# Filler transposes on TensorE in the waiting places at the head of an attention-plus-experts kernel

**Trace summary.** One profiled execution on the slowest core, in us unless ns is written; L12 is line 12 of the kernel. 1 busy time (PEld: TensorE's weight loads), 2 busy tenths in 40 slices (PEclk: granted clock), 3 DMA queues, 4 the chain that ended last, 5 costly groups with the idle time before them and its releaser, 6 DMA issues.

```text
span 265.7 us, 7755 instructions
## 1 busy us (share of the span) xinstructions
PE 246.9 (93%) x3015; PEld 112.8 (42%) x3029; DVE 218.5 (82%) x312; ACT 215.5 (81%) x518; POOL 124.1 (47%) x255
## 2 busy tenths in 40 slices
PE   6857999899899998999999899999999999999996
PEld 5423455444343323334333344355434423553474
DVE  3945999989999999999999889999989978631342
ACT  1799999997888888898979699765768887899821
POOL 7485758986854661170711845543105205424310
PEclk9999999999999999999999999999999999999999
DMA  7656235051120205000067000230112010233024
GB/s 230 208 115 124 63 72 120 9 126 43 26 62 7 60 7 47 19 9 4 12 111 243 21 5 6 43 22 20 27 43 60 9 23 0 47 97 84 20 41 140
DMA packets 43859, 16.11 MB, mean 61 GB/s; under 512 B 38064, under 2 KB 43312, under 8 KB 43824
## 3 DMA queue, kind: packets, MB, share of 16 engines
q1 hardware_dynamic: 43136, 14.84, 24.2%
q10 hardware_dynamic: 688, 0.79, 0.9%
HBM read 4.46 MB, written 2.10 MB: 25 GB/s over the span
## 4 chain that ended last, share of the span: by engine, by line
PE 58%; DVE 12%; ACT 7%; POOL 6%; DMA 6%; issue 6%; SPq 3%; ACTq 0%; POOLq 0%; DVEq 0%
PE ps L822 20%; PE ps L803 10%; DVE PM L664 9%; PE ps L785 7%; PE ps L861 5%; PE ps L842 4%; ACT PR L551 3%; PE ps L859 3%; SPq L346 2%; PE ps L758 2%; DMA STACKS<-MT 2%; PE ps L831 2%; PE ps L779 2%; POOL PR L459 2%; DMA STACKS<-MIXED 1%
## 5 line engine op out<-in xcount | busy, mean ns | idle before, releaser
L551 ACT ACTIVATE PR<-ps 128x512 f32<-128x512 f32 (+1 forms) x320 | 154.5, 575 | 21.5 <-PE ps L803 20.9
L664 DVE TENSOR_REDUCE PM<-ps 128x2 f32<-128x1024 f32 (+2 forms) x144 | 161.1, 1160 | 12.6 <-PE ps L785 10.9
L822 PE MATMUL ps<-PR,VA 128*32 128x512 f32 (+3 forms) x768 | 75.8, 494 | 0.6 <-POOL PR L459 0.2
L459 POOL TENSOR_SCALAR_AFFINE_SELECT PR<-PR 128x512 f32<-128x512 f32 x64 | 39.8, 638 | 66.3 <-ACT PR L551 66.2
L803 PE MATMUL ps<-STACKS 64*64 64x512 f16 (+3 forms) x768 | 67.3, 332 | 3.2 <-DMA STACKS<-MT 1.7
L785 PE MATMUL ps<-STACKS 64*64 64x512 f16 (+7 forms) x768 | 55.2, 319 | 0.9 <-ACT PR L551 0.5
L803 PEld LDWEIGHTS ps<-STACKS 64*64 64x64 f16 x768 | 27.1, 105 | 38.7 <-ACT PR L551 19.2
L822 PEld LDWEIGHTS ps<-PR,VA 128*32 128x32 f32 x768 | 18.1, 108 | 29.7 <-issue 25.0
L785 PEld LDWEIGHTS ps<-STACKS 64*64 64x64 f16 x768 | 20.9, 106 | 18.3 <-issue 6.3
L474 POOL TENSOR_TENSOR HB<-MIXED,GATE 128x512 bf16<-128x512 f32 x16 | 16.6, 1042 | 22.5 <-DVE MIXED L716 15.6
L758 PE MATMUL ps<-WP,XT 128*128 128x392 f32 x64 | 24.5, 510 | 2.3 <-ACT XT L497 2.3
(11 more groups left out here) (93 smaller groups left out, 248.8 us busy)
## 6 DMA issues: line engine op xcount, KB each, us to landing
X<-x SPq DMA_DIRECT2D x8, 256.0 KB, 6.3
out<-X SPq DMA_DIRECT2D x16, 128.0 KB, 1.8
MIXED<-w SPq DMA_DIRECT2D x3, 512.0 KB, 4.6
STACKS<-MT SPq DMA_DIRECT2D x64, 2.0 KB
WP<-w_proj ACTq DMA_DIRECT2D x1, 392.0 KB, 4.3
WO<-wo ACTq DMA_DIRECT2D x1, 256.0 KB, 6.5
STACKS<-MIXED SPq DMA_TRANSPOSE x16, 3.3
MT<-MPW SPq DMA_TRANSPOSE x16, 2.5
```

What stands on the lines that cost most here:

```text
L459: mask = g.affine_select(out=blk, in_=blk, compare_op=ALU.is_ge, fill=0.0, base=0, pattern=[[0, GRP], [1, P]], channel_multiplier=-1)
L551: a.activation(PR[:, k % RING, j, 0:width], bank(step)[:, 0:width], ACT.Exp, scale=scale_bits).then_inc(s_exp, 1)
L664: v_.tensor_reduce(maxima, two_banks(step)[:, :, 0:spots * wide_].rearrange("p h (s n) -> p h s n", n=wide_), AX.X, ALU.max).then_inc(m_ma ...
L822: mm = t_.matmul(o_bank(o)[VW * j:VW * (j + 1), CHUNK - width:CHUNK], VA[:, b * KVH + grp, kb, :], PR[:, n % RING, j, at:at + width], star ...
```

**Starting point.**

| what | value |
|---|---|
| median of 3 runs | 270.5 us (269.02 to 270.67) |
| the profiled execution | 267.47 us, span 265.7 us |
| TensorE busy | 246.9 us, 93% of the span |
| VectorE busy | 218.5 us, 82% |
| ScalarE busy | 215.5 us, 81% |
| GpSimd busy | 124.1 us, 47% |
| granted TensorE clock in 40 slices | 9 (90% or more) in each |

**Task.**

```python
xn = _layernorm(x, axis=-1)
# attention
q = (xn @ wq).reshape(b, t, 16, 16).transpose(0, 2, 1, 3)
k = (xn @ wk).reshape(b, t, 4, 16).transpose(0, 2, 1, 3)
v = (xn @ wv).reshape(b, t, 4, 16).transpose(0, 2, 1, 3)
q, k = apply_rope(q, cos, sin), apply_rope(k, cos, sin)
k, v = jnp.repeat(k, 4, axis=1), jnp.repeat(v, 4, axis=1)
attn = jnp.einsum('bhqd,bhkd->bhqk', q, k) / np.sqrt(16)
attn = jax.nn.softmax(jnp.where(causal_mask, -jnp.inf, attn), axis=-1)
attn_out = jnp.einsum('bhqk,bhkd->bhqd', attn, v).transpose(0, 2, 1, 3).reshape(b, t, 256) @ wo
# experts, in bfloat16
top_scores, selected = jax.lax.top_k(x_flat @ router_w.T, 2)
h = silu(x_e @ w1[e]) * (x_e @ w3[e])
routed = (h @ w2[e]) * softmax(top_scores)
return x + attn_out + routed_sum
```

**Change tried.** A new step, `filler` (letter `h`), stands at six places of TensorE's order: ahead of `p`, ahead of the first `x`, ahead of the fourth `j`, ahead of the sixth `x`, and ahead and behind the sixth `j`. It transposes the identity 4, 8, 9, 13, 6 and 6 times into its bank (7, 7, 7, 7, 7 and 0). Nothing reads the bank and no semaphore is raised. The banks of the other steps are the same as before.

```diff
 ORDER = dict(
     PE=(
-        "pxPxxxjjjjxxxjmjmmjxmmjxmxJmm...
+        "hphxPxxxjjjhjxhxxjmhjhmmjxmmjxmxJmm...
...
-    "01-23140231014556201624506702...
+    "7071-231402731701457506201624506702...
...
-FILLED = dict(range=1, ...
+FILLERS = [4, 8, 9, 13, 6, 6]
+FILLED = dict(filler=1, range=1, ...
...
         def bank_free(step, at=0):
             before = places[step][at][1]
             if before is None:
                 return
             kind, n = before
+            if kind == "filler":
+                return
             after(nc.tensor, READ_OUT[kind], ...
...
             for kind, n in steps_of("PE"):
                 step = (kind, n)
-                if kind == "range":
+                if kind == "filler":
+                    bank_free(step)
+                    for _ in range(FILLERS[n]):
+                        t_.transpose(bank(step)[:, 0:P], IDF[:], IDF[:])
+                elif kind == "range":
```

More of the change, by code:

```diff
@@ L113 @@
     PE=(
[L114 to L120, removed]
+        "hphxPxxxjjjhjxhxxjmhjhmmjxmmjxmxJmmxJmmmxJxmmJxmsmJxmsmmsssJmssmJmsssmxssmssmssmsssvmssssvmsssmsvmmJ"
+        "mmsssvmsssmvvssmmssrssmvsmssssmssmsvmsssmvmsssrrssmmssvmssvsmssvssmvmssmsvssmvmsmssvmsssvmsmssmssmss"
+        "smsvmmsssvsssmvmsmsssmrssmssmvmssmssvmsmssvmsmssvsssssssvvsssssssvmvssmvsmssrsssmmsrsmsssvmmsssvmsss"
+        "vsmmssvssmmssvssmvmsmssmsvssmsvmsssmvsmssvmsssmvssmssmrssssmvssmvmmssssrvsssssvmssvvmssmeasssrresssa"
+        "smssssEEssmemsvmssssvmsmsvvmssEessmvvmssmssmsrreEyssmssaymmssEyaemsssvssmvmmssyaEssmyssmmvvemssssvmm"
+        "ssvsssmvmssemssEaareevmsssyssssmvmssssEEssvmssssvmssvmsmssvemssmvmssvssmsseEvvssmEaeEssvssssssryEeas"
+        "sssvvssssyssssssyaessssssvvvssvssssssEyaeEassssvvvvErryayaaayyyy"),
     ACT=(
@@ L136 @@
 )
-KINDS = dict(W="largest", p="range", P="scales", n="moments", N="spread", R="deviations", z="norm", x="turned", j="project", J="projected", q="rotated", l="parts", k="stacks", m="maxima", M="rows",
+KINDS = dict(h="filler", W="largest", p="range", P="scales", n="moments", N="spread", R="deviations", z="norm", x="turned", j="project", J="projected", q="rotated", l="parts", k="stacks", m="maxima", M="rows",
              t="rows_turned", u="rows_placed", s="scores", v="product", r="untwisted", b="quotients", g="rank", G="weigh", c="cast", e="experts",
@@ L143 @@
 BANKS = (
[L144 to L152, removed]
+    "7071-231402731701457506201624506702560427670460136451036512035162350162503215071340753401-523402-532"
+    "05732403725--7015347031405370127051-20175-0237542306524035-2537-012750421-045-10356-0256-24056245064"
+    "526-04623-2360235601530156153-615301-50317-05634-3540167--013456720-345-70345673046730645-63501-5071"
+    "-03517-0135270123-5713457-3417-35671-3467-13674-6127046172307234-0264501-234560247--4162017456720345"
+    "16032541063715035612-5132-150723045--402613402136701426701356075124507642-052340123501235--013456-13"
+    "05-0651-305610753043750246324670-246017423-60142-630-13640-12046-20460742307--712405172-073425103405"
+    "712--35701273450172310457-1-03-2450673240524367----0213010234010")
+FILLERS = [4, 8, 9, 13, 6, 6]
+FILLED = dict(filler=1, range=1, turned=1, project=1, projected=1, maxima=2, scores=1, product=1, untwisted=1, experts=1, factors=1, flat=1, output=1)
 PARTS = {
```

**Estimate beforehand.** In the first 25 us TensorE was taken to wait for normalised tiles, ScalarE's copies and transposed stacks, not to bound the kernel. 270.5 plus about 0.1 us gave 270.6 us, between 268.9 and 272.4 us.

**After the run.** Faster: a run takes 0.71% less time than it did.

| | kernel before | with the fillers |
|---|---|---|
| median, 12 runs each | 269.69 us (267.87 to 272.33) | 267.64 us (266.26 to 268.44) |
| ratio, 95% interval | | 0.9929 [0.9904, 0.9953] |
| span of the profiled execution | 265.7 us | 265.2 us |
| TensorE busy | 246.9 us | 252.1 us |
| granted clock, 40 slices | 9 in each | 9 in each |

The kernel became 0.7% faster. Two things stand out. The profiled executions differ by only 0.5 us, while the medians differ by 2 us: the trace of before shows one of its better executions. And the runs of before spread over 4.5 us, those of the changed kernel over 2.2 us. The longest run of before, 272.33 us, lies over 1.5% above the fastest, counts as slow and stays out of the ratio; without it the spread of before is 2.8 us.

The account below looks back on a forecast made before the run.

Parts of the forecast that it names:

- That TensorE does not bound the head: First 25 us: TensorE works in short bursts and waits; at 18.29 us the chain runs through ScalarE's normalisation, two 0.98 us pieces.
- That the rows show no loss of rate, so that there is no gain: Projections in the head: four matmuls take 1.58 us after gaps of 1.03 and 1.07 us and without one; no gain expected.
- That the granted clock is full in every slice: Whole profile page: the clock row reads full everywhere, taken as a sign that idle stretches do not slow later matmuls.
- That the fillers fit, with 0 to 0.8 us of overrun: Groups of 8, 9, 13 and 6, at 0.11 to 0.16 us per transpose, against gaps of 1.02, 1.03, 1.98 and 1.07 us.
- the base: Time of the kernel before, taken as 270.5 us, to which the prediction added about 0.1 us.
- a time within 1% of before: Whole kernel: chance 0.78, against 0.10 for faster by over 1% and 0.12 for slower by over 1%.

**Why the prediction of no change was wrong.**

**Main cause.** In an execution of the kernel before, TensorE can run its first turned tiles and its first three projections, between 8 and 14 us, at half rate, and this work stands on the chain that ends last. One of two traces shows it. VectorE's second reduction to row maxima starts at 42.67 us in that execution and at 40.23 us in the one at full rate, 2.44 us apart, 0.28 us of it from a later first load. The first line is the execution at full rate:

```profile
40.23 0.28 DVE L672 TENSOR_REDUCE MX<-PM 128x16 f32<-128x128 f32 x1
42.67 0.27 DVE L672 TENSOR_REDUCE MX<-PM 128x16 f32<-128x128 f32 x1
```

Filling the 0.4 and 1.0 us of idle time between the warm-up and the first turned tile kept the full rate there. Runs show it. All six fillers took 0.9929 [0.9904, 0.9953] of the time before, and the same 46 instructions cut to one column, so that the array hardly works, took 1.0002 [0.9976, 1.0027]. The first two fillers alone gave 0.9926 [0.9893, 0.9959], and the same 12 instructions cut to one column 0.9982 [0.9951, 1.0013]. Ten more warm-up transposes with no filler at all gave 0.9914 [0.988, 0.9949]. The traces go with the times: the three versions that gained have no half-rate stretch between 8 and 14 us, and the two narrow ones, and the one with the last four fillers alone, have one.

**That TensorE does not bound the head.** Wrong. From 8.4 to 11 us the chain runs through TensorE, with 0.88 us of turned tiles and 1.33 us of the first projection at full rate, 1.47 and 2.63 us at half rate (the second block):

```profile
8.82 0.88 PE ps L748 x6
9.70 1.33 PE ps L758 x4
```

```profile
9.41 1.47 PE ps L748 x6
10.89 2.63 PE ps L758 x4
```

At full rate it comes back to TensorE from 14.82 to 16.87 us, and ScalarE sets the pace from 17 to 27 us, where the prediction looked. It does not when the rate is lost there: with the first two fillers alone the clock fell near 20 us, and two projections of 2.08 and 2.97 us stood on the chain.

**That the rows show no loss of rate, so that there is no gain.** This step failed: the gain was put at nothing, and it measured 2.05 us between the medians. It took one trace for all runs. The rows compared were right: four projection matmuls took 1.58 us after gaps and without, all of them from 14.8 us on. But that execution took 267.47 us, and the three timed runs known then took 269.02 to 270.67 us. The trace on hand showed an execution faster than every timed run, so it could not be taken to hold what cost those runs 1.6 to 3.2 us more. A second trace of the same kernel, 269.96 us, has the loss: 1.54 us for six transposes in place of 0.95 us.

**That the granted clock is full in every slice.** Also misread. The row says 1.00 from the start of the span, yet the eighteen warm-up transposes took 0.23 us each, and the same transposes take about 0.12 us from 7 us on. The row only shows falls that were recorded; a rate that has not yet risen reads as 1.00. The Trainium skill's page "TensorE: Matmul & The Clock Gate", Part 1 on the clock gate, states that the array starts at 1.2 GHz and that activity releases it to 2.4 GHz. The traces agree, with 0.21 us and about 0.12 us between transposes.

**That the fillers fit, with 0 to 0.8 us of overrun.** This held for the places it counted. The last five fillers took 0.12 to 0.15 us per transpose with the pipeline's fill, at full rate, and the fourth projection came 0.19 us later. The sum left out the first group of four: these took 0.21 us each, as the rate had not yet risen, and put the range step at 6.76 us in place of 6.54 us, with the first turned tile at 7.96 us in place of 7.94 us. The last four fillers earn nothing on balance: alone they made the kernel 0.34% slower [0.02%, 0.65%], and the first two without them were as fast as all six. They do keep the rate behind 20 us. With all six the mean granted clock was 0.999 or 1.00 in 12 of 12 runs. With the first two alone, four runs at 0.986 or 0.987 took 267.31 to 268.33 us (the traced one lost the rate from 20 to 27 us), and three at 0.994 or 0.999 took 266.1 to 266.55 us. So the last four seem to cost about as much as they save; in the trace of the changed kernel 0.98 us of them stands on the chain, but no run shows that this is the whole cost.

**Base and luck.** Of the 2.96 us between 270.6 us and the measured 267.64 us, 0.81 us is the base: the median of three runs was 270.5 us, that of twelve is 269.69 us. The prediction also gave 0.78 to a time within 1% of before, and 0.9929 is one. That is luck, as its reason for such a time was that there is nothing to gain.

**What stays open.** It is not settled how the 2.05 us divides between the head and the rest. Added TensorE instructions, wide or narrow, also moved the packets that fetch instructions, and every trace with them is 1.1 to 1.8 us shorter behind the second row maxima. With the first two fillers alone, and with the longer warm-up, these maxima came at 41.71 and 41.69 us, only 1.0 us ahead of the half-rate execution of before, and 1.6 us of the shorter span lie behind them. That part alone is not the gain: all 46 instructions at one column have it too and were no faster. In that trace, and in the one with the last four fillers alone, TensorE waits 1.76 and 1.68 us for a transfer of stacks, against 0.66 and 0.68 us in the two traces of the kernel before, so part of it is given back; this is read from single traces. Whether the 12 narrow instructions gained anything is not shown, as their interval includes 1. Why one execution of the same kernel raises the rate at 7 us and another near 14 us is not shown either.

**What to carry to other kernels.**

Compare the profiled execution's own time with the timed runs before arguing from its trace: if it is faster than all of them, the trace may lack what costs them their time. Judge TensorE's rate by the spacing of equal instructions, not by the clock row alone, and look at the first work behind a warm-up. When the chain runs through that work, extend the warm-up up to it, and check by a narrow copy of the filler that it is the busy array that helps. Here ten more warm-up transposes did as much as six filler steps.

**What the runs showed of the hardware.**

- The granted clock of a trace read 1.00 over a stretch in which all matmuls ran at half rate (10.5 to 11.5 us of the second trace of before), because the rate had not yet risen: the first entry in that trace's list of granted clocks is at 13.81 us. A fall after a first rise is shown: 0.50, the 1.2 GHz level.
- The rate fell behind idle stretches that were short: at 9.5 us behind gaps of 0.50 and 1.13 us in one trace, and near 20 us, with 1.96 us of work in the 4 us before, in another. When it rose or fell differed from run to run of one kernel.
- Transposes of the identity alone raised the rate: 28 in a row took 5.57 us, where 0.21 us each would make 5.9 us, and the tile behind them ran at full rate. The Trainium skill's page "TensorE: Matmul & The Clock Gate", Part 4 on the PE-mode transpose, gives times of bf16 transposes and states that transpose mode does not count as busy in the same way and does not engage the full clock. The traces here list float32 transposes as MATMUL and do not name a mode; for these instructions they differ from the page, and the measurement decides.
- A packet of 16 KB on the instruction queue coincided in time with a transposing transfer that took 3.7 us in place of 2.3 us. With instructions added to TensorE it met other transfers, in all six traces.
